# Scan stage of a state-space kernel: the decay of a step by one exponential of 1024 columns instead of two of 512

### What is the reference?

```python
dt_A = soft_clamp(dt[..., None] * A[None, None], -8.0, 8.0, 0.5)   # a tanh
dA = jnp.exp(dt_A)
def step(h, inp):
    dA_t, dB_t, x_t, C_t, t = inp
    h = h * dA_t + dB_t * x_t[:, :, None]
    nrm = jnp.sqrt(jnp.sum(h * h, axis=(1, 2), keepdims=True))
    fac = jnp.minimum(20.0 / (nrm + 1e-08), 1.0)
    h = jnp.where(t % 10 == 0, h * fac, h)
    y = jnp.einsum('bdn,bn->bd', h, C_t) + D_param * x_t
    return (h, y)
...
_, ys = jax.lax.scan(step, h0, xs)
```

### What does the change do?

One exponential writes all 1024 columns of dA. It waits until VectorE has read both halves of dA for the step before, and VectorE's first product of a step waits for the whole of it.

```diff
-        dA_ok = cnt("dA_ok", 2)
+        dA_ok = cnt("dA_ok", 1)
...
-                    pool.wait_ge(dA_ok.sem, dA_ok.at(t - ZR, 2))
+                    pool.wait_ge(dA_ok.sem, dA_ok.at(t - ZR))
...
-            def decay_exp(t, half):
-                if half == 0:
-                    act.wait_ge(th_ok.sem, th_ok.at(t))
+            def decay_exp(t):
+                act.wait_ge(th_ok.sem, th_ok.at(t))
                 if t:
-                    act.wait_ge(v_ok.sem, v_ok.at(t - 1, half + 1))
-                at = slice(half * WH, (half + 1) * WH)
-                act.activation(dA[:, at], z[:, t % ZR, at], ACT.Exp, scale=16.0).then_inc(dA_ok.sem, 1)
+                    act.wait_ge(v_ok.sem, v_ok.at(t - 1, 2))
+                act.activation(dA[:], z[:, t % ZR], ACT.Exp, scale=16.0).then_inc(dA_ok.sem, 1)
...
-                    decay_exp(t + 1, 0)
-                    decay_exp(t + 1, 1)
+                    decay_exp(t + 1)
...
             def decayed(t, half):
                 at = slice(half * WH, (half + 1) * WH)
-                v.wait_ge(dA_ok.sem, dA_ok.at(t, half + 1))
+                v.wait_ge(dA_ok.sem, dA_ok.at(t))
```

More of the change, by code:

```diff
@@ L1233, in _ @@
             decay_tanh(1)
-            decay_exp(0, 0)
-            decay_exp(0, 1)
+            decay_exp(0)
             for t in range(L):
```

### What did one profiled run look like?

One profiled execution on the slowest core, in us unless ns is written; L12 is line 12 of the kernel. 1 busy time (PEld: TensorE's weight loads), 2 busy tenths in 40 slices (PEclk: granted clock), 3 DMA queues, 4 the chain that ended last, 5 costly groups with the idle time before them and its releaser, 6 DMA issues. The chain is left out here.

```text
span 1703.2 us, 32818 instructions
## 1 busy us (share of the span) xinstructions
PE 1465.5 (86%) x10216; PEld 904.0 (53%) x10216; DVE 1393.5 (82%) x2668; ACT 1202.6 (71%) x1990; POOL 1101.4 (65%) x756
## 2 busy tenths in 40 slices
PE   4988888888888889788988888889888885888888
PEld 2444444444444444455555555555555554777765
DVE  4787788888888886688899998999899974888866
ACT  3555555555555555687889897998888865888874
POOL 3555555555555555777898897988889855555510
PEclk9999999999999999677799897988799887999999
DMA  4455656555555657667556555656556623222103
GB/s 125 119 177 175 188 179 182 182 177 167 167 167 168 186 181 217 165 164 162 154 150 158 155 152 138 158 156 155 139 155 157 153 70 89 75 74 76 47 2 99
DMA packets 274822, 245.41 MB, mean 144 GB/s; under 512 B 22672, under 2 KB 244752, under 8 KB 274704
## 3 DMA queue, kind: packets, MB, share of 16 engines
q1 hardware_dynamic: 274704, 243.97, 51.5%
HBM read 159.48 MB, written 84.41 MB: 143 GB/s over the span
## 5 line engine op out<-in xcount | busy, mean ns | idle before, releaser
L1099 POOL TENSOR_TENSOR s_z<-e_a,s_dtb 128x1024 f32<-128x1024 f32 x168 | 392.3, 2369 | 2.5 <-DMA s_dtb<-dt 2.5
L414 POOL TENSOR_TENSOR m_hid<-m_hb,m_cb 128x512 f32<-128x512 f32 x128 | 201.6, 1575 | 278.7 <-DVE m_hb L782 278.6
L1267 DVE TENSOR_TENSOR s_a<-s_h,s_dA 128x512 f32<-128x512 f32 x512 | 328.1, 684 | 12.0 <-ACT s_dA L1204 12.0
L1204 ACT ACTIVATE s_dA<-s_z 128x512 f32<-128x512 f32 x512 | 288.4, 596 | 54.2 <-DVE s_a L1267 51.8
L1282 DVE TENSOR_TENSOR s_h<-s_a,s_U 128x512 f32<-128x512 f32 x460 | 294.9, 684 | 5.8 <-PE s_U L1125 5.8
L1196 ACT ACTIVATE s_z<-s_z 128x1024 f32<-128x1024 f32 x256 | 266.8, 1042 | 8.1 <-POOL s_z L1099 8.0
L636 ACT ACTIVATE m_sl<-m_gu 128x512 f32<-128x512 f32 x144 | 85.7, 595 | 223.3 <-PE m_gu L472 223.1
L1125 PE MATMUL s_U<-s_dtx,s_bd 32*128 32x256 f32 x1344 | 207.9, 432 | 30.6 <-DVE s_h L1282 26.3
L1099 POOL TENSOR_TENSOR s_z<-e_a,e_dtb 128x1024 f32<-128x1024 f32 x88 | 206.3, 2372 | 0.0
L1125 PEld LDWEIGHTS s_U<-s_dtx,s_bd 32*128 32x128 f32 x1344 | 128.6, 202 | 84.9 <-DVE s_h L1282 30.1
L471 PE MATMUL m_gu<-m_xnT,m_gate_w 128*128 128x512 f32 x288 | 161.7, 645 | 0.8 <-DVE m_hb L782 0.8
(11 more groups left out here) (201 smaller groups left out, 2819.7 us busy)
## 6 DMA issues: line engine op xcount, KB each, us to landing
m_cb<-cs SPq DMA_DIRECT2D x64, 512.0 KB, 8.5
bcd<-m_bcd SPq DMA_DIRECT2D x32, 1024.0 KB, 12.1
s_dtb<-dt SPq DMA_DIRECT2D x168, 128.0 KB, 2.9
e_dtb<-dt SPq DMA_DIRECT2D x88, 128.0 KB, 2.9
s_dtx<-dtx SPq DMA_DIRECT2D x84, 128.0 KB, 3.0
s_bd<-bcd SPq DMA_DIRECT2D x84, 128.0 KB, 3.1
s_cd<-bcd SPq DMA_DIRECT2D x168, 64.0 KB, 2.8
G<-m_G SPq DMA_DIRECT2D x16, 512.0 KB, 2.9
```

The costliest lines, as they stand in the source:

```text
L414: pool.tensor_tensor(hid[:, s], hb[:, s], cb[:, p, j], ALU.mult).then_inc(hid_ok.sem, 1)
L1099: pool.tensor_tensor(z[:, t % ZR].rearrange("p (n d) -> p n d", n=4), a16[:], dtb[j % RING][:, t % 4].unsqueeze(1).broadcast_to([P, 4, DI] ...
L1204: act.activation(dA[:, at], z[:, t % ZR, at], ACT.Exp, scale=16.0).then_inc(dA_ok.sem, 1)
L1267: v.tensor_tensor(a[:, at], h[:, (t - 1) % HR, at], dA[:, at], ALU.mult).then_inc(v_ok.sem, 1)
```

### How fast was the old version?

| what | value |
|---|---|
| time, median of 3 runs | 1710.32 us (1708.38 to 1721.88) |
| the profiled execution | 1705.03 us, span 1703.2 us |
| the scan: first exponential to last product a | 694.5 to 1399.6 us |
| busy between 700 and 1395 us (695 us) | VectorE 638.17, ScalarE 602.28, GpSimd 601.27, TensorE matmul 617.37 us |
| one exponential of 512 columns (line 1204) | 596 ns, 512 of them |
| one product a of 512 columns (line 1267) | 684 ns, 512 of them |
| one tanh of 1024 columns (line 1196) | 1042 ns, 256 of them |

### Faster or slower?

Change in run time: +1.1%.

The changed kernel takes 1731.41 us (median of 4 runs, 1729.5 to 1735.26) against 1709.65 us (median of 4 runs, 1708.38 to 1721.88): ratio 1.0114, 95% interval 1.0064 to 1.0164. It is slower by 1.1%, 21.8 us by the medians. The profiled execution grew from a span of 1703.2 to one of 1731.1 us, 27.9 us, and 27.6 of that lie in the scan: from the first to the last product a it takes 731.4 us instead of 703.8. What follows takes this one pair of executions apart.

What follows compares the result with a forecast made beforehand. The prediction took VectorE to bound the scan in ordinary steps. Loop 24 us plus late squares 13 us made 37 us, of which other waits should absorb some 7, giving 1740 us, range 1718 to 1760.

Steps and rivals of the forecast that it cites:

- The mechanism that it named: In the scan, one dA buffer makes the exponential wait for both halves of a, taking away its overlap with VectorE's h.
- off the path: ScalarE is beside VectorE's path in the scan, so the 0.10 us per step it saves buys almost nothing.
- the loop of product, exponential and next product: In ordinary steps, a, exponential and next a wait in turn: 0.14 us per step, 24 us over some 170 steps.
- the late squares at the 26 bounds: At each bound, ScalarE's squares follow the later exponential, so squares, factor and waiting h come 0.5 us later: 13 us.
- another 0.10 us to wake VectorE: In an ordinary step, the estimated delay from the exponential's end at 1109.82 to the next a at 1109.92.
- VectorE's other waits: Waits in VectorE's scan, on the gating above all, should absorb some 7 us of the 37 us loss.

### Why was the prediction right, and which terms were wrong?

The prediction was slower by over 1%: 1740 us, between 1718 and 1760. Measured were 1731.41 us, 1.0114 times the kernel before; the interval, 1.0064 to 1.0164, shows a loss but not that it is over 1%. The mechanism that it named is the one that costs; two of its three terms had the wrong size or sign, and the sum came near by luck.

**The main cause is the exponential's late start.** With one buffer for the decay, the wide exponential cannot begin until VectorE has read both halves of the one before. With that wait alone, and the two halves kept, the kernel took 1721.94 us against 1702.95, ratio 1.0111. With the other half of the change alone, VectorE waiting for the whole decay, it took 1699.38 us, ratio 0.9962, so that half of the change is not the cause. The 25.7 us that ScalarE saved (288.4 to 262.7 us busy) were off the path, as the prediction said: VectorE had waited for an exponential only 5.3 us in all.

**Where it is felt: more at the squares than in the loop.** At every tenth step, a bound, ScalarE squares h behind its exponential, and VectorE's next h waits for the factor made from the sum. The prediction gave the loop of product, exponential and next product 24 us of its 37, and the late squares at the 26 bounds 13. The loop exists, but measured 0.05 us a plain step (2.39 to 2.44) and not 0.14. The mis-sized step is "with another 0.10 us to wake VectorE, an estimate from the wake-up the other way": the next product started 0.03 us after the exponential's end. Two records also came in 0.01 us shorter each. So the loop is worth 8 us, and it isn't needed for the loss: halves with a late start had plain steps of 2.39 us and lost as much. The late squares were sized nearly right: 0.41 us per bound by the medians (3.16 to 3.57 us from the first product a to the end of the second square) instead of 0.5, and 10.3 us in the 26 steps that wait for the factor instead of 13. When only the 26 exponentials just ahead of the squares were wide, the kernel took 1720.92 us against 1702.04, ratio 1.0115.

**The step that failed** is that VectorE's other waits, "on the gating above all, should absorb some 7". Every fourth step VectorE gates an output that TensorE has summed, and its waits for that grew from 21.7 to 35.7 us. Its waits for the drive and for the exponential fell by 4.5 us, so the other waits added 9.5 us where the prediction took off 7. The waits on the gating occur mostly where TensorE is slow: in the changed kernel one of the products that the gating reads took 609 ns on the mean where the gating waited and 408 where it did not, and at one such wait the 32 products took 3.64 us at a granted clock of 0.50, against 1.93 us at 1.00 in the kernel before. The loop 16 us too large and the other waits some 16 us on the wrong side nearly cancelled; that the sum was better than its terms is luck.

**What stays open** is how much of the gating's part the change causes. These waits differed from kernel to kernel without following the exponential: 15.5 us with the coarse wait of VectorE alone, 25.4 with the late start alone, 35.7 with the change. The kernel before did not hold still either: in 27 executions it took 1694.03 us at a mean granted clock of 0.924 to 1714.31 us at 0.898. The change's four executions had 0.891 to 0.899 and took 1729.5 to 1735.26 us; so some 15 to 21 us are left at about the same clock, an estimate from these executions, and what lies above that in the 27.9 us of the profiled pair may be the clock's. Why the clock was lower is not shown. With early halves in three steps of ten the bounds were as early as before (97.3 us against 96.8 in the 26 steps), yet the gating waited 47.9 us at a mean clock of 0.77 within the scan and the kernel took 1742.18 us. So late squares are enough to cost 1.1%, but it is not shown that early ones bring it back; and as each ratio is known to some 9 us only, the loop's 8 us are read from the traces and not from a time. Moving the gating one step later to take the clock out made TensorE wait 95.5 us for it instead, and decided nothing.

### What carries over to other kernels?

A split instruction on an engine that is off the path can be what lets it start early: with a single buffer between two engines, merging halves moves the start to the end of the reader's last half, and what stands behind it in that engine's order moves too, here by 0.41 us. Look there for a rare, longer chain, as the squares of every tenth step here, and price that before the loop in the common step. Where TensorE's granted clock swings between its two levels, as here, the waits for it can differ by ten microseconds or more between kernels that differ only in other engines' waits (15.5 to 47.9 us here), and no term of a sum should count on them to absorb anything.

### What was not expected of the hardware?

- With the decay kept in SBUF, VectorE's product of two SBUF tensors beside GpSimd's product took 1429 ns on the mean and up to 2856, where 683 were needed with one operand in PSUM; GpSimd slowed from 2367 to 2754 ns, and the kernel to 2110.23 us. The Trainium skill, "SBUF — State Buffer", section "Who interferes with whom", says that a VectorE instruction with two SBUF inputs contends with a GpSimd instruction that reads SBUF, and that the order of issue decides which of the two blocks. The trace agrees in both engines' durations: both grew, and VectorE's median stayed at 693 ns, so about half of the products were hardly held (259 of 512 took under 720 ns) and 203 took over 1500 ns. In this kernel the decay in PSUM was worth more than its single buffer.
- The wake-up was not the same both ways: 0.10 us from the end of VectorE's product to the start of the exponential, 0.03 us from the end of the exponential to VectorE's next product.
